# Five quads of edges made by matmuls per chunk instead of four, in a two-layer graph network kernel

## The chip, the cores and the metric

The kernel runs on one core of one Trainium2 chip. The metric is the device time of the whole program in microseconds (us), from the first to the last instruction with what lies around it. The kernel before takes 10507.17 us (median of 3 runs, 10503.2 to 10507.66).

## The reference

There are 12500 nodes with 16 features and 412500 edges, sorted by target. Each edge has a source node, a target node, an edge attribute of 16 numbers, a relation (of 90) and a type (of 8). Two layers run one after the other, each followed by a residual and a layer norm:

```python
# layer 0: a 16x16 matrix per relation, scaled by a scalar score of source, edge attribute and target
W_rel = jnp.matmul(w_comp, V).reshape(90, 16, 16)
h_src = h[src]
e = jnp.concatenate([h_src @ Ws.T, he @ Ws.T, h[dst] @ Ws.T], axis=1) @ Wa.T
msg = jnp.einsum('ei,eio->eo', h_src, W_rel[rel_type]) * e
h_out = jax.ops.segment_sum(msg, dst, num_segments=n_nodes)
...
# layer 1: a 16x16 matrix per type, then a GRU cell on the summed messages
A = edge_emb[edge_type].reshape(-1, 16, 16)
msg = jnp.einsum('emh,eh->em', A, features[edge_src])
m = jax.ops.segment_sum(msg, edge_dst, num_segments=N_NODES)
...
h_new = (1.0 - z) * n + z * features
```

So each layer needs, for each edge, one of 90 (or 8) matrices applied to the features of the source node, and then sums over runs of edges with one target.

## The kernel before, in words

The edges lie as 128 rows (one for each partition) of 3224 columns. A column is one edge for each partition, 128 edges. The columns are worked off in 52 chunks of 62 columns (`CHUNK`), in layer 0 and again in layer 1. A transformed source row (17 numbers in layer 0, 16 in layer 1) is had in one of two ways:

- By table. Ahead of the edge loop of a layer the products of all nodes with all matrices are written to a table in device memory. `gather` (L513 to L520) then fetches, with one indirect DMA for each column issued by GpSimd (POOL), the 128 rows that the column's edges name. The first `own` columns of a chunk come this way.
- By products. The last `share` columns of a chunk are made with matmuls. They are split into quads of 4 columns (`QUADS` = 4 of them; in layer 0 the first is of 2 columns, whose source rows were fetched ahead of the loop, hence `KNOWN`), and a quad into two duos of 2 columns. For each quad TensorE (PE) spreads the keys of its edges over the partitions (`spread_quad`, L666), ScalarE (ACT) makes one-hot matrices of them (`one_hot`, L874 to L882; in layer 1 VectorE does two of the eight blocks, `rest_one_hot`, L1215), PE multiplies them with the nodes' features in 8 blocks of 3 bf16 parts (L690, 48 matmuls in a duo) and with the relation or type matrices (L700), and VectorE (DVE) picks and sums (`make_rows`, L1193 to L1207).

With widths 2, 4, 4, 4 layer 0 has `share` 14 and `own` 48. With 4, 4, 4, 4 layer 1 has `share` 16 and `own` 46.

The order on each engine is written out by hand, two chunks to a pass of a hardware loop. `chunk_by_products` is PE's order: it spreads the next quad's keys, then multiplies the two duos of this one. `chunk_rows` is DVE's. While PE multiplies chunk n+1, DVE finishes chunk n between its duos (`with_quad`): scores of the edges at quad 0, the weighing of the messages at quad 1, and running sums along the columns (`scan`, 32 in layer 0, 16 in layer 1), spread over the quads by `SCAN_WITH`. The scan with k = 15 (layer 0) or the last one (layer 1) frees the buffer of gathered rows: only then may POOL issue the gathers of chunk n+2. ACT stores the finished sums by DMA. When a layer's chunks are done, rows are fetched for each node and the layer norm follows.

## Time and profile before

| | us |
|---|---|
| median of the runs | 10507.17 |
| the profiled execution's own time | 10507.66 |
| its span, first to last instruction | 10505.9 |
| PE busy, share of the span | 46% |
| POOL busy | 48% |
| ACT, DVE busy | 33%, 33% |
| mean granted clock of PE | 0.663 |

A granted clock of 1 is 2.4 GHz and one of 0.5 is 1.2 GHz. No engine is busy for half of the time. The profiled execution and the median differ by 0.5 us, so the rows below stand for the runs.

### The profile page before, as it was taken

What the parts mean: (1) busy time and instruction counts of PE and PEld (TensorE: products, weight loads), DVE (VectorE), ACT (ScalarE), POOL (GpSimd) and SP (SyncE); (2) the same over time, 40 slices, a digit from 0 to 9 for tenths busy, and PEclk for the clock granted to TensorE, in tenths of its full rate; (3) what the DMA queues carried; (4) which work ended last, traced back from release to release, by engine and by line L of the source; (5) the groups of instructions that cost most, each with busy time, mean ns of one, the idle gap of its engine ahead of it and who ended that gap; (6) DMA issues with size and microseconds to landing.
All of it is one profiled execution on the core that took longest, in us unless ns stands there. A gap on an engine that the chain in (4) does not pass through costs nothing.

```text
span 10505.9 us, 112976 instructions
## 1 busy us (share of the span) xinstructions
PE 4838.7 (46%) x42173; PEld 3805.2 (36%) x42173; DVE 3442.0 (33%) x7996; ACT 3487.1 (33%) x4281; POOL 5028.8 (48%) x5301
## 2 busy tenths in 40 slices
PE   2444444444444444444434455445554455544554
PEld 0143333333333333333323444334443344433443
DVE  2343333333333333333422333223332233322333
ACT  2432333332233333233323333333333333333333
POOL 5535544445554444555354444444444444444444
PEclk6566666666666666666656677666666666666665
DMA  4500111011011011101110111011110111101111
GB/s 148 198 17 21 22 22 22 18 22 22 20 22 22 18 22 22 22 20 22 29 33 8 10 10 10 8 10 10 10 10 8 10 10 10 10 8 10 10 10 11
DMA packets 663670, 248.36 MB, mean 24 GB/s; under 512 B 539840, under 2 KB 636985, under 8 KB 662966
## 3 DMA queue, kind: packets, MB, share of 16 engines
q0 software_dynamic: 169440, 48.05, 4.9%
q10 hardware_dynamic: 421870, 84.39, 4.5%
q1 hardware_dynamic: 72296, 115.06, 3.2%
q8 instruction: 40, 0.66, 0.0%
q14 instruction: 24, 0.20, 0.0%
HBM read 81.76 MB, written 164.99 MB: 23 GB/s over the span
## 4 chain that ended last, share of the span: by engine, by line
issue 42%; PE 37%; another core or an unknown queue 12%; ACT 5%; DVE 2%; DMA 1%; ACTq 0%; SPq 0%; POOL 0%; DVEq 0%; POOLq 0%
PE ps_table L690 30%; PE ps_table L700 4%; ACT hot_key L874 4%; PE ps_misc L666 2%; DMA relation_table<-scanned 1%; ACT hot_key L879 0%; ACT hot_type L875 0%; DVE scanned L1157 0%; PE ps_table L810 0%; PE ps_table L778 0%; ACT scanned L846 0%; ACTq L830 0%; PE ps_misc L765 0%; DVE source L1198 0%
## 5 line engine op out<-in xcount | busy, mean ns | idle before, releaser
L690 PE MATMUL ps_table<-node_parts,hot_key 128*128 128x192 bf16 (+1 forms) x34944 | 3957.3, 262 | 4750.8 <-issue 4739.8
L690 PEld LDWEIGHTS ps_table<-node_parts,hot_key 128*128 128x128 bf16 x34944 | 3132.8, 102 | 5449.7 <-issue 5393.4
L874 ACT ACTIVATE hot_key<-ps_misc,less_key 128x512 bf16<-128x512 f16 x2912 | 1722.1, 702 | 6482.0 <-PE ps_misc L666 3523.1
L518 POOL DMA_INDIRECT rows<-relation_table,idx x2496 | 2390.4, 958 | 2407.2 <-DVE scanned L1157 1652.0
L518 POOL DMA_INDIRECT rows<-type_table,idx x2392 | 2256.9, 944 | 2611.2 <-DVE scanned L1157 1865.8
L1193 DVE TENSOR_TENSOR picked<-ps_table,hot_tile 128x416 f32<-128x416 f32 x728 | 422.2, 580 | 5511.2 <-remote 2925.4
L879 ACT ACTIVATE hot_key<-hot_key,ones 128x3072 bf16<-128x3072 bf16 (+1 forms) x364 | 1172.6, 3221 | 11.8
L1198 DVE TENSOR_REDUCE source<-picked 128x32 f32<-128x416 f32 x728 | 625.9, 860 | 24.9
L1207 DVE TENSOR_REDUCE rows<-by_in 128x32 f32<-128x512 f32 (+1 forms) x780 | 547.9, 702 | 26.7
L1202 DVE TENSOR_TENSOR by_in<-ps_table,source 128x512 f32<-128x512 f32 (+1 forms) x728 | 513.7, 706 | 25.1
L1157 DVE TENSOR_TENSOR_SCAN scanned<-cont,scanned,rows 128x62 f32<-128x62 f32 x1664 | 419.0, 326 | 2.0
L700 PE MATMUL ps_table<-rel_mats,hot_type 90*128 90x272 bf16 x1872 | 331.9, 300 | 160.5 <-issue 131.1
L1215 DVE TENSOR_SCALAR hot_key<-hot_key 128x1024 bf16<-128x1024 bf16 x208 | 88.8, 427 | 937.0 <-ACT hot_type L875 913.5
L666 PE MATMUL ps_misc<-ident_f,match_cols 128*128 128x128 f16 x3016 | 298.3, 238 | 189.2 <-issue 135.2
L666 PEld LDWEIGHTS ps_misc<-ident_f,match_cols 128*128 128x128 f16 x3016 | 228.8, 106 | 246.1 <-issue 168.1
L700 PEld LDWEIGHTS ps_table<-rel_mats,hot_type 90*128 90x128 bf16 x1872 | 180.2, 100 | 277.0 <-issue 224.0
L875 ACT ACTIVATE hot_type<-ps_misc,less_type 96x512 bf16<-96x512 f16 (+1 forms) x364 | 257.2, 707 | 0.0
L518 POOL DMA_INDIRECT sums<-scanned,group_row x196 | 185.4, 946 | 121.6 <-issue 55.8
L1157 DVE TENSOR_TENSOR_SCAN scanned<-cont,scanned,he_dot 128x62 f32<-128x62 f32 x832 | 208.3, 324 | 0.0
L700 PE MATMUL ps_table<-type_mats,hot_type 96*128 96x256 bf16 x832 | 171.1, 286 | 29.1 <-issue 29.1
L529 POOL DMA_INDIRECT t_sb<-in_x,src_sb x104 | 98.6, 948 | 73.8 <-DMA dst_after<-in_dst 42.4
L638 PE MATMUL ps_table<-rel_stack,xT 128*128 128x510 bf16 x294 | 123.0, 548 | 0.0
(207 smaller groups left out, 1863.2 us busy)
## 6 DMA issues: line engine op xcount, KB each, us to landing
scanned<-scanned ACTq DMA_DIRECT2D x52, 992.0 KB
rows<-relation_table,idx POOLq DMA_INDIRECT x2496
rows<-type_table,idx POOLq DMA_INDIRECT x2392
relation_table<-scanned SPq DMA_DIRECT2D x50, 765.0 KB
relation_table<-t_buf SPq DMA_DIRECT2D x48, 765.0 KB
scanned<-scanned ACTq DMA_DIRECT2D x52, 496.0 KB
he<-in_edge_attr SPq DMA_DIRECT2D x52, 434.0 KB
type_table<-t_buf SPq DMA_DIRECT2D x14, 448.0 KB
```

The costliest lines, as they stand in the source:

```text
L518: pool.indirect_dma_start(out=rows[:, k, :], out_offset=None, in_=table, in_offset=bass.IndirectOffsetOnAxis(ap=index[:, k:k + 1], axis=0) ...
L666: last = pe.transpose(match_bank[:, k, c * P:(c + 1) * P], match_cols[:, parity, k, at:at + 1].to_broadcast([P, P]), ident_f16[:, :])
L690: pe.matmul(ps_table[duo][:, 0, t * BLOCK_W:t * BLOCK_W + width], hot_key[:, b, g, edges], node_parts[:, part, g:TILES:BLOCKS, :], start=( ...
L700: last = pe.matmul(ps_table[duo][:, 1 + t, 0:lay.outs * D], hot[:, edges], mats_part, start=(k == 0), stop=(k == len(lay.mats) - 1))
L874: act.activation(hot_key[:, b, g, :], match_bank[:, 0, :], ACT.Abs, bias=less_key[:, g:g + 1])
L875: act.activation(types, match_bank[own, 1, 0:lay.widths[q] * P], ACT.Abs, bias=less_type[own, lay.n:lay.n + 1]).then_inc(match_sb[lay.n], 1)
L879: last = act.activation(hot_key[:, b, 0:last_block, :], hot_key[:, b, 0:last_block, :], ACT.Relu, bias=ones[:, 0:1], scale=-1.0)
L1157: return dve.tensor_tensor_scan(scanned[:, h, :, at + f], cont[:, :], messages[:, :, f], scanned[:, 1 - h, CHUNK - 1, at + f:at + f + 1], ...
L1193: dve.tensor_tensor(picked[:, :, :, :], ps_table[duo][:, 0, 0:DUO * BLOCK_W].rearrange("p (t j f) -> p t j f", t=DUO, f=D), hot_tile[:, ha ...
L1198: dve.tensor_reduce(source[:, :, :], picked[:, :, :, :].rearrange("p t j f -> p t f j"), AX, ALU.add).then_inc(match_step[lay.n], 1)
L1202: dve.tensor_tensor(by_in[:, :, 0:lay.outs, :], ps_table[duo][:, 1:1 + DUO, 0:lay.outs * D].rearrange("p t (o i) -> p t o i", i=D), source ...
L1207: dve.tensor_reduce(lay.rows[:, half, lay.own + own:lay.own + own + DUO, 0:lay.outs], by_in[:, :, 0:lay.outs, :], AX, ALU.add).then_inc(ro ...
```

## The change

`QUADS` becomes 5 for both layers. The widths are then 2, 4, 4, 4, 4 in layer 0 (`share` 18, `own` 44) and five times 4 in layer 1 (`share` 20, `own` 42): in each chunk four columns fewer are gathered by POOL and four more are made by products. `SCAN_WITH` of layer 0 gets five entries, so that the 32 scans lie beside five quads. Buffers that are as wide as `share` grow.

```diff
-QUADS = (4, 4)
+QUADS = 5
...
-        self.quads = QUADS[n]
         self.strips, self.mats, self.outs, self.rows = strips, mats, outs, rows
-        self.widths = [DUO] * known + [QUAD] * (self.quads - known)
+        self.widths = [DUO] * known + [QUAD] * (QUADS - known)
         self.share = sum(self.widths)
         self.own = CHUNK - self.share
...
-        match_i = sb("match_i", [P, 2, SHARE], I32)
-        match_cols = sb("match_cols", [P, 2, 2, SHARE], F16)
-        hot_tile = sb("hot_tile", [P, 2, SHARE, BLOCK_TILES])
+        match_i = sb("match_i", [P, 2, QUADS * QUAD], I32)
+        match_cols = sb("match_cols", [P, 2, 2, QUADS * QUAD], F16)
+        hot_tile = sb("hot_tile", [P, 2, QUADS * QUAD, BLOCK_TILES])
...
-                for q in range(lay.quads):
-                    if lay.known <= q < lay.quads - 1:
+                for q in range(QUADS):
+                    if lay.known <= q < QUADS - 1:
                         spread_quad(lay, m, parity, q + 1)
...
-                    if q == lay.quads - 3 and not last:
+                    if q == QUADS - 3 and not last:
                         keys(lay, m + 1, 1 - parity, base)
...
-            SCAN_WITH = (range(0), range(8), range(8, 20), range(20, 2 * D))
+            SCAN_WITH = (range(0), range(4), range(4, 12), range(12, 24), range(24, 2 * D))
```

The other lines of the diff put `QUADS` where `lay.quads` stood, with the same meaning.

PE, in the loop of layer 0, from the end of a chunk's second quad on, before (L700 the matrices' products, L666 the spread of keys, L690 the one-hot products):

```order
L700 MATMUL ps_table<-rel_mats,hot_type 128x272 x6
L291 REGISTER_ALU
L666 MATMUL ps_misc<-ident_f,match_cols 128x128 x8
L291 REGISTER_ALU
L690 MATMUL ps_table<-node_parts,hot_key 128x208 x6
L690 MATMUL ps_table<-node_parts,hot_key 128x192 x18
L690 MATMUL ps_table<-node_parts,hot_key 128x208 x6
L690 MATMUL ps_table<-node_parts,hot_key 128x192 x18
L700 MATMUL ps_table<-rel_mats,hot_type 128x272 x6
L661 REGISTER_ALU
L291 REGISTER_ALU
L666 MATMUL ps_misc<-ident_f,match_cols 128x128 x2
```

And the same place after, where the line numbers are two lower:

```order
L698 MATMUL ps_table<-rel_mats,hot_type 128x272 x6
L289 REGISTER_ALU
L664 MATMUL ps_misc<-ident_f,match_cols 128x128 x8
L289 REGISTER_ALU
L688 MATMUL ps_table<-node_parts,hot_key 128x208 x6
L688 MATMUL ps_table<-node_parts,hot_key 128x192 x18
L688 MATMUL ps_table<-node_parts,hot_key 128x208 x6
L688 MATMUL ps_table<-node_parts,hot_key 128x192 x18
L698 MATMUL ps_table<-rel_mats,hot_type 128x272 x6
L289 REGISTER_ALU
L688 MATMUL ps_table<-node_parts,hot_key 128x208 x6
L688 MATMUL ps_table<-node_parts,hot_key 128x192 x18
```

Before, the spread of 2 columns for the coming chunk (`hot_known`) stands between the duos of this quad, the last but one of the chunk. After, the quad runs both duos without it; the small spread stands between the duos of the next quad, so that one more full quad (a spread of 8, two duos of 48 products, two groups of 6) lies in the chunk.

DVE, in the loop of layer 0, around the scans that free the gathered rows, before (quad 2):

```order
L1193 TENSOR_TENSOR picked<-ps_table,hot_tile 128x416
L1186 REGISTER_ALU
L1198 TENSOR_REDUCE source<-picked 128x32
L1186 REGISTER_ALU
L1202 TENSOR_TENSOR by_in<-ps_table,source 128x544
L1207 TENSOR_REDUCE rows<-by_in 128x34
L1157 SCALAR_TENSOR_TENSOR scanned<-cont,scanned,rows 128x62 x8
L1157 SCALAR_TENSOR_TENSOR scanned<-cont,scanned,he_dot 128x62 x4
```

And after (quad 3; the first rows named are again those of duo 0):

```order
L1191 TENSOR_TENSOR picked<-ps_table,hot_tile 128x416
L1184 REGISTER_ALU
L1196 TENSOR_REDUCE source<-picked 128x32
L1184 REGISTER_ALU
L1200 TENSOR_TENSOR by_in<-ps_table,source 128x544
L1205 TENSOR_REDUCE rows<-by_in 128x34
L1155 SCALAR_TENSOR_TENSOR scanned<-cont,scanned,rows 128x62 x4
L1155 SCALAR_TENSOR_TENSOR scanned<-cont,scanned,he_dot 128x62 x8
```

The last scans of `rows`, by which the buffer comes free, move from quad 2 of four to quad 3 of five, and stand behind four scans there instead of eight. On POOL nothing moves; the loop of layer 0 issues 88 gathers in a pass instead of 96, that of layer 1 84 instead of 92.

## Rows read from the trace of the kernel before

**Rows 1.** The page, groups of instructions: out<-in xcount | busy, mean ns | idle before, releaser.
```profile
L690 PE MATMUL ps_table<-node_parts,hot_key 128*128 128x192 bf16 (+1 forms) x34944 | 3957.3, 262 | 4750.8 <-issue 4739.8
...
L518 POOL DMA_INDIRECT rows<-relation_table,idx x2496 | 2390.4, 958 | 2407.2 <-DVE scanned L1157 1652.0
L518 POOL DMA_INDIRECT rows<-type_table,idx x2392 | 2256.9, 944 | 2611.2 <-DVE scanned L1157 1865.8
```
**Rows 2.** The page, the chain that ended last, by engine.
```profile
issue 42%; PE 37%; another core or an unknown queue 12%; ACT 5%; DVE 2%; DMA 1%; ACTq 0%; SPq 0%; POOL 0%; DVEq 0%; POOLq 0%
```
**Rows 3.** Timeline of POOL and PE, layer 0: start, length, what, idle before.
```profile
2080.23 0.96 POOL L518 DMA_INDIRECT rows<-relation_table,idx  x1 [31.82 <-DVE scanned L1157]
...
2080.49 4.20 PE L690 MATMUL ps_table<-node_parts,hot_key 128*128 128x208 bf16 x48
...
2124.56 0.32 PE L690 MATMUL ps_table<-node_parts,hot_key 128*128 128x192 bf16 x1 [2.48 <-issue]
2127.36 0.32 PE L690 MATMUL ps_table<-node_parts,hot_key 128*128 128x192 bf16 x1 [2.48 <-issue]
...
2139.27 0.95 POOL L518 DMA_INDIRECT rows<-relation_table,idx  x1 [0.30 <-issue]
...
2144.86 0.32 PE L690 MATMUL ps_table<-node_parts,hot_key 128*128 128x192 bf16 x1 [1.08 <-issue]
```
**Rows 4.** Stretches: start:end, length, busy (x instructions) by engine, PE's clock, DMA.
```profile
core 0: us, PE busy (x) PEld busy (x) DVE busy (x) ACT busy (x) POOL busy (x), PEclk, DMA share, GB/s
417.90:528.50 110.60, 18.58 (x73) 8.83 (x74) 0.00 (x0) 9.60 (x11) 73.45 (x78) 0.52 0.08 6
529.20:581.10 51.90, 50.45 (x570) 48.41 (x570) 39.54 (x73) 44.61 (x56) 2.84 (x3) 0.98 0.04 12
2057.60:2080.20 22.60, 21.88 (x238) 20.90 (x237) 21.17 (x48) 19.88 (x24) 0.00 (x0) 0.93 0.07 22
2085.20:2145.50 60.30, 11.76 (x50) 5.04 (x49) 5.77 (x16) 5.17 (x4) 41.87 (x44) 0.53 0.12 23
5191.70:5222.50 30.80, 30.49 (x334) 29.07 (x332) 27.29 (x58) 19.20 (x22) 0.00 (x0) 0.96 0.00 1
5569.80:5619.40 49.60, 49.60 (x600) 49.17 (x598) 37.66 (x77) 44.68 (x58) 1.21 (x2) 1.00 0.01 2
```
**Rows 5.** Timeline of POOL: the first gather of a chunk, in both layers.
```profile
2172.35 0.96 POOL L518 DMA_INDIRECT rows<-relation_table,idx  x1 [32.14 <-DVE scanned L1157]
...
8055.79 0.94 POOL L518 DMA_INDIRECT rows<-type_table,idx  x1 [36.52 <-DVE scanned L1157]
...
8149.58 0.94 POOL L518 DMA_INDIRECT rows<-type_table,idx  x1 [36.67 <-DVE scanned L1157]
```
**Rows 6.** Timeline of PE between quads: layer 0, then layer 1.
```profile
2069.12 0.61 PE L666 MATMUL ps_misc<-ident_f,match_cols 128*128 128x128 f16 x8
...
2080.05 0.61 PE L666 MATMUL ps_misc<-ident_f,match_cols 128*128 128x128 f16 x8
...
8034.58 0.61 PE L666 MATMUL ps_misc<-ident_f,match_cols 128*128 128x128 f16 x8
...
8043.55 0.61 PE L666 MATMUL ps_misc<-ident_f,match_cols 128*128 128x128 f16 x8
```
**Rows 7.** Timeline of ACT: one quad of layer 0, and the start of the next.
```profile
2069.86 4.73 ACT L874 ACTIVATE hot_key<-ps_misc,less_key 128x512 bf16<-128x512 f16 x8 [1.38 <-PE ps_misc L666]
2074.43 0.71 ACT L875 ACTIVATE hot_type<-ps_misc,less_type 90x512 bf16<-90x512 f16 x1
2075.16 3.71 ACT L879 ACTIVATE hot_key<-hot_key,ones 128x4096 bf16<-128x4096 bf16 x1
2078.78 0.71 ACT L882 ACTIVATE hot_type<-hot_type,ones 90x512 bf16<-90x512 bf16 x1
...
2080.78 4.73 ACT L874 ACTIVATE hot_key<-ps_misc,less_key 128x512 bf16<-128x512 f16 x8 [0.39 <-PE ps_misc L666]
```
**Rows 8.** Timeline of ACT: one quad of layer 1, and the wait ahead of it.
```profile
8035.31 4.73 ACT L874 ACTIVATE hot_key<-ps_misc,less_key 128x512 bf16<-128x512 f16 x8 [0.90 <-PE ps_misc L666]
```

## What the change was expected to do

> **What bounds the kernel now.** I read the page's groups of instructions first. PE's one-hot products are the costliest group, yet their idle time (4750.8 us) is larger than their busy time, and the trace shows nothing that PE waited for: it is all "issue" [rows 1]. In the chain that ended last, 42% of the span is that same "issue" and 37% PE, with POOL at 0% [rows 2]. So PE sets the end, and half of its time goes to something that is no semaphore.
>
> The timeline shows when. POOL starts the gathers of a chunk at 2080.23; a duo of 48 matmuls begun at 2080.49 still takes 4.20 us, and then PE falls to one matmul in 2.80 us, until some 5.6 us after the last gather begins (2139.27 to 2144.86) [rows 3]. The stretches put numbers on it. While gathers run PE gets through 50 matmuls in 60.3 us, at a granted clock of 0.53, and DVE and ACT are nearly idle behind it (5.77 and 5.17 us). Without gathers it does 238 in 22.6 us [rows 4]. I call the first state the crawl.
>
> Is the crawl tied to the gathers, or to a place in the program? Two chunks' worth of gathers in a row (417.9 to 528.5) let only 73 matmuls through, and the two chunks that follow without gathers run 570 in 51.9 us; layer 0's last chunk, which has none behind it, runs 334 in 30.8 us from end to end; the first chunks of layer 1 run 600 in 49.6 us while POOL waits [rows 4]. The crawl comes and goes with the gathers wherever they fall.
>
> Nobody needs the gathered rows in a hurry: POOL itself idles 31.8 to 32.1 us before each chunk's gathers in layer 0 and some 36.6 us in layer 1, waiting for the scan that frees the buffer [rows 3, 5]. The gathers cost time only because PE crawls meanwhile. A chunk's period is therefore gather time plus the time in which PE does the rest of the chunk at full speed. Layer 0: 2172.35 − 2080.23 = 92.12 us, that is 60.3 of gathers and 31.8 to 32.1 of waiting. Layer 1: 8149.58 − 8055.79 = 93.79, that is 57.1 and 36.7 [rows 3, 5].
>
> **What the change takes away.** Four gathers in each chunk of each layer. One gather's pitch is 0.944 us plus 0.30 us of issue (rows 1 and 3), 1.248 with what rounding leaves; 4 × 1.248 = 4.99 us. In layer 0 the mean is 958 ns because about one gather in a chunk is longer, which does not depend on their number. Since PE resumes a fixed 5.6 us after the last one begins [rows 3], the crawl is shorter by the same 4.99 us. In those 4.99 us PE would have done 4.99/2.80, about two matmuls, which now run at full speed for about 0.2 us.
>
> **What it adds.** One quad a chunk: 8 transposes, 96 one-hot products, and 12 (layer 0) or 4 (layer 1) matrix products; 116 or 108 matmuls. No gathers lie over it, so the gather-free rates hold.
> - Layer 0: 570 matmuls in 51.9 us is 0.091 us each, 334 in 30.8 us is 0.092 [rows 4]: 10.6 us for 116. From one spread to the next there are 10.93 us (2069.12 to 2080.05) [rows 6], but that gap holds the 2-column spread and its wait of about 1 us, which a chunk has once and which is not doubled. That leaves 9.9. ACT's own work for a quad is 4.73+0.71+3.71+0.71 = 9.86 us, and it waits 1.38 us for PE ahead of one quad and 0.39 ahead of the next [rows 7]; it is nearly as long as PE's, so it is the floor. I take 10.2, between the two and nearer to the spread's.
> - Layer 1: 8043.55 − 8034.58 = 8.97 us from spread to spread [rows 6]; by the rate 600 in 49.6 us, 108 matmuls take 8.93 [rows 4]. ACT waits 0.90 for PE there [rows 8], so PE is the longer one. I take 9.0.
> - DVE gets two duos more. It was busy 21.17 of 22.6 us beside PE in layer 0 [rows 4], but those hold the scores and most scans of a chunk, which do not grow; the new scan table thins them out. Even with a chunk's scores and scans laid on its duos, DVE took 27.29 us for six duos while PE took 30.49 [rows 4]: 4.5 us a duo at most against PE's 5.1. The added quad gives it slack. If it were late, the end of a quad's products would wait on it; I count nothing.
>
> **What it moves.** The scan that frees the gathered rows comes one quad later in layer 0 and stands behind four scans instead of eight there. This shifts where in the chunk the crawl falls, not how long it lasts: whatever PE does in the 5 us before the crawl begins it need not do behind it. In layer 1 the place among the quads stays. I count nothing for both; the cover is that the crawl's length hangs only on the gathers, and if that fails it is the first or third rival below. The loop stage alone changes; the 104 rows fetched ahead, the tables, the node stages keep their counts.
>
> **The sum.** Layer 0: 10.2 − 4.99 + 0.2 = +5.4 us a chunk, 52 chunks, +281. Layer 1: 9.0 − 4.99 + 0.2 = +4.2, 52 chunks, +219. Each of the 52 sets of gathers and of the 52 chunks of products stands once in the chain, the two sets issued at the layer's start too, so no chunk is left out. Together +500 on the profiled execution's own 10507.66, or the median's 10507.17, which is the same: 11007 us, 4.8% slower.
>
> **Bounds.** Low: the added quad costs only ACT's floor, 9.86 in layer 0 and, with ACT's wait of 0.90 taken off 8.97, 8.1 in layer 1. 52 × (4.87 + 3.1) = 414: 10922. High: the quad costs its full 10.93 in layer 0, in layer 1 as much as I found by the spreads for layer 0, 9.9, and 0.4 go for work out of the crawl. 52 × (6.34 + 5.31) = 606: 11113.
>
> **Rivals.**
> 1. *The crawl is bound to the code, not to the gathers.* The added quad then costs 10.2 and 9.0, and fewer gathers give nothing: 52 × 19.2 = +998, 11506 us. For it: in the loop the crawl does fall on the same duo of each chunk. Against: the gather-free chunks [rows 4].
> 2. *The other side: POOL is the pace and PE has room.* If PE's "issue" idle of 4740 us were room that more matmuls could fill, the quad would cost nothing and the period would shrink with the gathers: 104 × 4.99 = −519, 9989 us. The place is the gather window of every chunk. It decides if the added 116 matmuls can pass within the 60 us of gathers on top of the 50. For it: POOL is the busiest engine and PE is idle through half of the window. Against: only 73 matmuls passed in 110.6 us although their one-hot inputs lay ready [rows 4], and POOL waits a third of each period for DVE, which waits for PE.
> 3. *A longer loop costs PE at its back edge.* Layer 1's loop pass grows from 864 matmuls and 864 weight loads to 1080 and 1080. The trace shows no stall there now: first gathers in successive chunks wait 36.52 and 36.67 us [rows 5], one of them with the back edge in it. The nearest row for PE without supply is the 5.6 us that it takes to resume after gathers. One such stall in each of 25 passes is 140 us; half of it as a middle case gives 11077, all of it 11147. Code that PE runs for the first time went at full speed (600 in 49.6 us) [rows 4], which speaks against.
>
> The Trainium skill ("Runtime: NRT & Kernel Launch", section on instruction fetch mechanics) gives PE's instruction memory as 2048 instructions, refilled in blocks by a DMA queue of its own, and says that a taken branch to a target outside the window stalls. By it layer 1's pass would go from inside that size (1728) to outside (2160), which is this third rival; and a supply that comes by DMA would fit a crawl that lasts as long as the gathers do. No row of this trace shows the fetches themselves.
>
> **How the numbers follow.** The sum has a chance of 0.86. Rival 1 gets 0.03, rival 2 0.05, rival 3 0.05 and no change 0.01. The predicted time is 11007. The range takes in the bounds, with 8 us cut at the lower end, since that end needs every term at its limit, and most of rival 3: 10930 to 11130. A measurement of this kernel tells about 0.2% from no change. Faster: 0.05, the second rival. Same: 0.01. Slower: 0.94.
>
> **What would show it.** Right: in the profile after, POOL's wait before a chunk's first gather is about 42 us in layer 0 and 46 in layer 1; the periods are about 97.5 and 98; the gather windows still show one matmul in 2.8 us and end about 5 us after the last gather; PE's busy time rises by about a quarter of its products while the idle "issue" time of those products falls by about 5 us a chunk. Wrong: periods shorter than before with as many matmuls (rival 2), a crawl as long as before or one in a stretch without gathers (rival 1), waits that differ by several us between odd and even chunks in layer 1 (rival 3), DVE named ahead of PE's products (the slack was none), or an added quad that takes well over 11 us.

## The result

The changed kernel takes 10948.7 us (median of 4 runs, 10932.45 to 10951.68) against 10507.42 us for the kernel before in the same comparison: a ratio of 1.0418, 95% interval 1.0399 to 1.0436. The forecast was 11007, range 10930 to 11130. The time grew by 441 us where the sum said 500.

The page of the changed kernel, the lines that answer to [rows 1] and [rows 2], and the queue that brings instructions:

```profile
L688 PE MATMUL ps_table<-node_parts,hot_key 128*128 128x192 bf16 (+1 forms) x44928 | 4668.7, 260 | 2775.8 <-issue 2770.1
L516 POOL DMA_INDIRECT rows<-type_table,idx x2184 | 2065.5, 946 | 3093.1 <-DVE scanned L1155 2418.3
L516 POOL DMA_INDIRECT rows<-relation_table,idx x2288 | 2229.8, 975 | 2674.8 <-DVE scanned L1155 1982.2
...
q8 instruction: 511, 8.37, 0.3%
...
PE 48%; issue 42%; ACT 4%; another core or an unknown queue 4%; DMA 1%; DVE 1%; ACTq 0%; SPq 0%; POOL 0%; DVEq 0%; POOLq 0%
```

PE still sets the end and POOL waits longer than before for DVE's scan. Nothing moved to another bound. PE's idle time in all, the span less its busy time, fell from 5667 to 5151 us, 5.0 us a chunk, as forecast. The "issue" time of the one-hot products alone fell by 1970 us, because the crawl now lies in part on other matmuls. Two things are new. The mean gather of layer 0 went from 958 to 975 ns. And the instruction queue carried 511 packets; on the page before it carried 40 (`q8 instruction: 40, 0.66, 0.0%`). From 1000 to 4750 us of the kernel before, with a crawl in every chunk, that queue brings not one packet. So the crawl is not PE waiting for instructions that come by DMA, which the prediction thought would fit.

The timeline of the changed kernel: layer 0 first (it answers to [rows 3] and [rows 5]), then layer 1, where the two PE rows are the first spread and the first duo of a loop pass:

```profile
2028.00 1.92 POOL L516 DMA_INDIRECT rows<-relation_table,idx  x1 [38.77 <-DVE scanned L1155]
...
2087.83 0.27 PE L664 MATMUL ps_misc<-ident_f,match_cols 128*128 128x128 f16 x1 [1.14 <-issue]
...
2123.24 1.91 POOL L516 DMA_INDIRECT rows<-relation_table,idx  x1 [39.40 <-DVE scanned L1155]
...
7517.21 0.94 POOL L516 DMA_INDIRECT rows<-type_table,idx  x1 [54.17 <-DVE scanned L1155]
7615.25 0.95 POOL L516 DMA_INDIRECT rows<-type_table,idx  x1 [45.83 <-DVE scanned L1155]
...
7684.78 1.03 PE L664 MATMUL ps_misc<-ident_f,match_cols 128*128 128x128 f16 x8 [2.83 <-issue]
7685.60 6.70 PE L688 MATMUL ps_table<-node_parts,hot_key 128*128 128x208 bf16 x48
...
7717.91 0.94 POOL L516 DMA_INDIRECT rows<-type_table,idx  x1 [50.45 <-DVE scanned L1155]
7814.44 0.95 POOL L516 DMA_INDIRECT rows<-type_table,idx  x1 [44.32 <-DVE scanned L1155]
```

Two differences from the forecast are to be seen. Layer 0's wait is 38.8 to 39.4 us and not 42, and its period here 95.2, not 97.5 (94.2 over 44 chunks). Layer 1's waits are uneven from chunk to chunk, and at 7684.78, in a stretch without gathers, PE stands still for 2.83 us ahead of the spread and then takes 6.70 us for a duo that takes 4.20 elsewhere. Such idle times are 2.5 to 5.5 us long and come once in two chunks. Layer 1's chunks now take about 100 us each (two chunks from 7517.21 to 7717.91), not 98: 102.7 and 97.8 in turn, as means over the layer.

Stretches of the changed kernel in layer 0 (start:end, length, busy and count by engine, clock, DMA), to be held against [rows 4]: the crawl, the stretch without gathers, and the first 8.5 us after the release of POOL:

```profile
2033.80:2087.50 53.70, 12.11 (x63) 5.58 (x61) 4.82 (x12) 5.16 (x4) 37.96 (x40) 0.57 0.13 26
2088.00:2123.20 35.20, 32.95 (x344) 30.94 (x344) 28.07 (x57) 28.72 (x34) 0.00 (x0) 0.88 0.05 16
2028.00:2036.50 8.50, 8.44 (x99) 7.96 (x96) 3.90 (x9) 8.05 (x13) 6.67 (x7) 1.00 0.06 7
```

The last line is the surprise: 99 matmuls still pass at a granted clock of 1.00 (2.4 GHz) while the gathers have long begun. Before, the same stretch lasted about 5.9 us with 61 to 71 matmuls. I cut the successive periods of layer 0 at the first gather, at the first idle "issue" time of PE and at PE's resumption. Means of three periods in us:

| layer 0, a chunk | full speed after the first gather | crawl | full speed without gathers | period |
|---|---|---|---|---|
| before | 5.9 | 58.5 | 27.8 | 92.2 |
| after | 8.7 | 51.2 | 34.4 | 94.3 |
| difference | +2.7 | −7.3 | +6.6 | +2.0 |

So the products added 9.3 us (the forecast said 10.2 and 0.2), and the crawl shrank by 7.3 us (the forecast said 4.99). DVE's last scan of layer 0 ends at 5351.1 instead of 5238.5, +113 us of the profiled execution's +424; the other +311 come after it, in layer 1. The forecast had +281 and +219. The total came out near, and inside the range, because the two errors have opposite signs. That is luck.

### The profile page after: what moved, and what is told of

It is laid out like the page before. It is cut to its first block, busy times and chain, and to the rows that moved or that the text cites. A ratio compares the mean times of both kernels' runs of the same rounds, so it can differ in the third digit from the quotient of the medians.

```text
span 10930.1 us, 139324 instructions
## 1 busy us (share of the span) xinstructions
PE 5779.2 (53%) x53821; PEld 4786.9 (44%) x53821; DVE 4059.6 (37%) x8932; ACT 4413.2 (40%) x5373; POOL 4678.1 (43%) x4885
## 4 chain that ended last, share of the span: by engine, by line
PE 48%; issue 42%; ACT 4%; another core or an unknown queue 4%; DMA 1%; DVE 1%; ACTq 0%; SPq 0%; POOL 0%; DVEq 0%; POOLq 0%
PE ps_table L688 39%; PE ps_table L698 5%; PE ps_misc L664 3%; ACT hot_key L872 2%; DMA relation_table<-scanned 1%; ACT hot_type L873 0%; ACT scanned L844 0%; PE ps_table L808 0%; ACTq L828 0%; PE ps_misc L763 0%; DVE scanned L1155 0%; PE ps_table L776 0%; ACT hot_key L877 0%; PE ps_hist L763 0%
## 5 line engine op out<-in xcount | busy, mean ns | idle before, releaser
L688 PE MATMUL ps_table<-node_parts,hot_key 128*128 128x192 bf16 (+1 forms) x44928 | 4668.7, 260 | 2775.8 <-issue 2770.1
L688 PEld LDWEIGHTS ps_table<-node_parts,hot_key 128*128 128x128 bf16 x44928 | 4005.6, 102 | 3362.3 <-issue 3284.4
L872 ACT ACTIVATE hot_key<-ps_misc,less_key 128x512 bf16<-128x512 f16 x3744 | 2216.7, 703 | 5980.5 <-remote 4455.5
L516 POOL DMA_INDIRECT rows<-type_table,idx x2184 | 2065.5, 946 | 3093.1 <-DVE scanned L1155 2418.3
L516 POOL DMA_INDIRECT rows<-relation_table,idx x2288 | 2229.8, 975 | 2674.8 <-DVE scanned L1155 1982.2
L1191 DVE TENSOR_TENSOR picked<-ps_table,hot_tile 128x416 f32<-128x416 f32 x936 | 542.3, 579 | 5272.2 <-remote 4725.4
L877 ACT ACTIVATE hot_key<-hot_key,ones 128x3072 bf16<-128x3072 bf16 (+1 forms) x468 | 1513.9, 3235 | 15.3
L1196 DVE TENSOR_REDUCE source<-picked 128x32 f32<-128x416 f32 x936 | 806.6, 862 | 32.1
L1205 DVE TENSOR_REDUCE rows<-by_in 128x32 f32<-128x512 f32 (+1 forms) x988 | 694.2, 703 | 33.8
L1200 DVE TENSOR_TENSOR by_in<-ps_table,source 128x512 f32<-128x512 f32 (+1 forms) x936 | 660.9, 706 | 32.2
L698 PE MATMUL ps_table<-type_mats,hot_type 96*128 96x256 bf16 x1040 | 210.5, 282 | 37.7 <-issue 37.6
```

The lines of the kernel that those rows point to most:

```text
L516: pool.indirect_dma_start(out=rows[:, k, :], out_offset=None, in_=table, in_offset=bass.IndirectOffsetOnAxis(ap=index[:, k:k + 1], axis=0) ...
L688: pe.matmul(ps_table[duo][:, 0, t * BLOCK_W:t * BLOCK_W + width], hot_key[:, b, g, edges], node_parts[:, part, g:TILES:BLOCKS, :], start=( ...
L698: last = pe.matmul(ps_table[duo][:, 1 + t, 0:lay.outs * D], hot[:, edges], mats_part, start=(k == 0), stop=(k == len(lay.mats) - 1))
L872: act.activation(hot_key[:, b, g, :], match_bank[:, 0, :], ACT.Abs, bias=less_key[:, g:g + 1])
L877: last = act.activation(hot_key[:, b, 0:last_block, :], hot_key[:, b, 0:last_block, :], ACT.Relu, bias=ones[:, 0:1], scale=-1.0)
L1191: dve.tensor_tensor(picked[:, :, :, :], ps_table[duo][:, 0, 0:DUO * BLOCK_W].rearrange("p (t j f) -> p t j f", t=DUO, f=D), hot_tile[:, ha ...
```

## Experiments

Three more chips were used: the second for one layer at a time, four gathers fewer and three quads; the third for the changed kernel again, the loops written out and `scan_place`; the fourth for the rest. Periods given as means are over 44 chunks of a layer, its first and last ones left out. The kernel before takes 10560, 10557 and 10555 us there, and each ratio is against runs on the same chip.

### One layer at a time, and the changed kernel again

```diff
-QUADS = (4, 4)
+QUADS = (5, 4)    # only0, with the scan table of five entries
+QUADS = (4, 5)    # only1
```

> Five quads in layer 0 alone (layer 1 keeps four, 46 gathers). The trace after the change shows layer 0 ending about 110 us later than before and layer 1 taking about 315 us more. If the two layers are independent, this kernel takes 10507 + 110, about 10620 us. The sum of the prediction had 281 us for this layer: 10788. If the layers share something (size of the whole program, for one), it lies elsewhere.

> Five quads in layer 1 alone. Independent layers: 10507 + 315 to 330, about 10830 us, with waits of POOL that alternate between chunks as in the trace after the change. The prediction's sum without a stall at the loop's back edge had 219: 10726.

> The changed kernel again, unaltered, beside the three that follow, since times differ by about half a per cent between chips. Expected within 0.5% of 10949 us, and 4 to 5% above the kernel before.

Measured: layer 0 alone 10737.16 us, ratio 1.0169 (1.0152 to 1.0186), +177. Layer 1 alone 10932.2, ratio 1.0353 (1.0336 to 1.037), +372. The changed kernel 11106.21, ratio 1.0519 (1.0501 to 1.0536), +549, which is the sum of the two, if from another chip. The layers are independent. All three are dearer than expected from the first chip (+110, +315 to 330, and within 0.5% of 10949): the price of the change is 5.2% on the third chip and 4.2% on the first, each outside the other's interval, so the size depends on the chip too. The shares are as on the first chip: layer 0 costs less than forecast, layer 1 more. The timeline of the changed kernel on the third chip, layer 1:

```profile
7181.59 1.03 PE L664 MATMUL ps_misc<-ident_f,match_cols 128*128 128x128 f16 x8 [5.42 <-issue]
7182.41 5.97 PE L688 MATMUL ps_table<-node_parts,hot_key 128*128 128x208 bf16 x48
...
7214.00 0.95 POOL L516 DMA_INDIRECT rows<-type_table,idx  x1 [54.15 <-DVE scanned L1155]
7312.45 0.95 POOL L516 DMA_INDIRECT rows<-type_table,idx  x1 [46.23 <-DVE scanned L1155]
7418.79 0.95 POOL L516 DMA_INDIRECT rows<-type_table,idx  x1 [54.12 <-DVE scanned L1155]
```

The periods are 98.45 and 106.34, the waits 46 and 54, in turn. Two chunks are one pass of the loop, and the 5.42 us stand where the pass begins.

Where does that jump lie? With four quads in layer 1 the first spread of a pass comes in the gather window: 8.5 us after the chunk's first gather in the kernel before, and 14.0 us after it in `only0`, where layer 1 is unchanged. With five it comes 74.0 us after it (7181.59, first gather at 7107.62), 22.7 us after the last gather, since the added quad stands between the release of POOL and the jump. The rows are of `before`, then of `only0`:

```profile
7024.29 0.94 POOL L518 DMA_INDIRECT rows<-type_table,idx  x1 [37.02 <-DVE scanned L1157]
7032.76 0.33 PE L666 MATMUL ps_misc<-ident_f,match_cols 128*128 128x128 f16 x3 [0.88 <-issue]
...
7031.49 0.94 POOL L518 DMA_INDIRECT rows<-type_table,idx  x1 [38.09 <-DVE scanned L1157]
7045.53 0.82 PE L666 MATMUL ps_misc<-ident_f,match_cols 128*128 128x128 f16 x6 [4.39 <-issue]
```

In `only0` the instruction queue carries 142 packets from 6000 to 9000 us, in layer 1, and in the kernel before none. So there even the unchanged pass is fetched anew and PE stands 4.39 us at its jump, but within the crawl, and the period stays 94.7 us, as in the kernels with four quads in layer 1 on the other two chips (94.6, 94.7). Why the same pass is fetched in one kernel and not in the other stays open.

### The loops of PE written out

```diff
-            with pe.Fori(1, PAIRS - 1) as i:
+            for i in range(1, PAIRS - 1):
```

(both layers' loops of PE; `unroll01` in the changed kernel, `unroll_before` in the kernel before)

> The changed kernel with TensorE's loops over chunks written out in both layers, so that no branch is taken there. Theory: in layer 1 a pass of the loop no longer stays in TensorE's instruction memory and the jump back costs a stall (5.4 us of idle and what the slow clock takes behind it, seen in the trace of the kernel with five quads in layer 1 alone). Written out, layer 1 saves 3 to 9 us in each of 25 passes: 75 to 225 us less than the changed kernel; POOL's waits in layer 1 no longer alternate and lie near 45 to 46 us. Rival: the stall is one of streaming instructions from device memory at all, loop or not: no change.

> The kernel before with TensorE's loops over chunks written out in both layers, so that all its instructions have to be fetched, as those of the changed kernel are. If fetching alone changes how long TensorE runs on after the gathers begin (the 8.4 us of layer 0), it shows here too: layer 0 faster by 50 to 150 us. If fetching costs time, slower. If neither, the same within 0.3%.

Measured: the changed kernel written out takes 10916.58 us, ratio 1.034 (1.0323 to 1.0357), 190 us less than the changed kernel on the same chip. The kernel before written out takes 10555.3, ratio 0.9998 (0.9988 to 1.0007): no change. Timeline of the changed kernel with the loops written out, layer 1:

```profile
7257.30 0.61 PE L664 MATMUL ps_misc<-ident_f,match_cols 128*128 128x128 f16 x8
...
7269.62 0.94 POOL L516 DMA_INDIRECT rows<-type_table,idx  x1 [46.32 <-DVE scanned L1155]
7368.41 0.94 POOL L516 DMA_INDIRECT rows<-type_table,idx  x1 [46.66 <-DVE scanned L1155]
7465.83 0.94 POOL L516 DMA_INDIRECT rows<-type_table,idx  x1 [45.30 <-DVE scanned L1155]
```

The alternation is gone, the wait is the forecast's 46 and the period its 98 (98.79, 97.42). The back edge (the jump at the end of a pass) costs 2 × (102.25 − 98.21) = 8.1 us a pass by the mean periods. From the first gather of layer 1 to its last period the loop takes 187 us less written out, 7.8 in each of 24 passes, and layer 0's periods are the same in both (95.5). By the rows: 5.42 of idle time, 1.77 in the slow duo (5.97 for 4.20) and 0.42 in the spread, 7.6. Fetching alone does not hurt: written out, the two kernels bring 419 and 327 packets through the instruction queue, and the second, which brought 40 as a loop, loses nothing that shows.

The Trainium skill ("Runtime: NRT & Kernel Launch", section on instruction fetch mechanics) says that a taken branch to a target outside the window forces a fetch before execution goes on. The trace of the changed kernel agrees as far as it shows: PE stands 5.42 us idle at the jump of layer 1. The section puts the window at two blocks. The trace of the kernel before does not bear that out for PE: there it jumps back over 1728 matmuls and weight loads in layer 1 and the queue brings nothing, so the measurement decides. The same section names such stalls as one reason for full unrolling. Here that gained 190 us for the changed kernel and nothing (0.9998) for the kernel before.

### Four gathers fewer, the products as before

```diff
-                    gather(..., layers[0].own, rows0_in[h])
+                    gather(..., layers[0].own - (0 if isinstance(i, int) else 4), rows0_in[h])
```

(likewise in layer 1, and DVE's wait counts accordingly)

> The kernel before with four quads, and from the third chunk of each layer on with 44 and 42 gathers instead of 48 and 46; the last four gathered columns keep the rows of an earlier chunk, so four columns a chunk are left out of the work. It tells what fewer gathers are worth alone. If the crawl lasts as long as the gathers do: 100 chunks x 4.8 to 5.0 us less, about 10015 us. If the crawl is tied to the code: 10507.

Measured: 10005.48 us, ratio 0.9475 (0.946 to 0.9491), −555 us. Timeline of POOL, layer 0:

```profile
2001.03 0.96 POOL L518 DMA_INDIRECT rows<-relation_table,idx  x1 [32.17 <-DVE scanned L1157]
2087.59 0.96 POOL L518 DMA_INDIRECT rows<-relation_table,idx  x1 [31.01 <-DVE scanned L1157]
2175.57 0.96 POOL L518 DMA_INDIRECT rows<-relation_table,idx  x1 [33.21 <-DVE scanned L1157]
```

The waits of layer 0 stay where [rows 3] and [rows 5] have them, and its period falls to 86.6 and 88.0. The gain is 5.5 us for four gathers (555 over 100 chunks; the first two sets of a layer keep their number), but the layers differ. On the same chip a period of layer 0 with four quads and all gathers is 92.15 us (`only1`) and becomes 87.03, which is 5.1 less, the four pitches of 4.99 and hardly more. One of layer 1 is 94.71 (`only0`) and becomes 88.75, 6.0 less; 1.0 of it is POOL's wait, which falls from 37.6 to 36.6. The four columns are left out of the work here, as in the next two kernels columns or their indexing are.

### Hardly any gathers, and rows by plain DMAs

```diff
+                    gather(..., layers[0].own - (0 if isinstance(i, int) else 40), rows0_in[h])   # few_gathers, both layers
...
+                for k in range(layers[0].own):                                                     # plain_sp, layer 0, on SyncE
+                    sp.dma_start(rows0[:, h, k, :], table0[k * P:(k + 1) * P, :]).then_inc(rows0_in[h], 16)
```

> The kernel before, with 8 and 6 gathers a chunk from the third chunk of each layer on instead of 48 and 46; 40 gathered columns a chunk are left out and keep old rows. If the crawl is there only while gathers run, a period is what TensorE needs for its 356 or 432 matmuls at full speed and a little more, about 36 and 38 us: near 4900 us in all, granted clock near 1. If something else makes TensorE crawl, its one matmul in 2.8 us stays in each chunk and the time stays above 9000.

> The kernel before with the gathers of layer 0 (by GpSimd, indirect) replaced by as many plain DMAs of the same size (128 rows of 17 numbers each) from SyncE's queue; they fetch fixed rows, so the indexing of layer 0 is left out. Layer 1 is unchanged. Theory A: the crawl comes from GpSimd's making of descriptors. Then TensorE does not crawl in layer 0, whose periods fall to 34 to 60 us: 1700 to 3000 us less. Theory B: it comes from many small transfers as such. Then TensorE crawls while these run, too, and layer 0's period stays above 80 us.

Measured: few gathers 5181.9 us, ratio 0.4909 (0.49 to 0.4919), at a mean granted clock of 0.87; the periods are 38.9 and 40.6 us, so the time is 280 us above what was expected. Plain DMAs in layer 0: 7474.27 us, ratio 0.7081 (0.7067 to 0.7096), 3081 us less, a little more than the 3000 of theory A. The stretches of the kernel with few gathers, in layer 0 and layer 1:

```profile
1500.00:2500.00 1000.00, 875.96 (x9181) 795.96 (x9179) 792.10 (x1778) 762.66 (x900) 199.50 (x208) 0.94 0.14 41
3500.00:4500.00 1000.00, 939.81 (x10654) 905.85 (x10651) 728.59 (x1560) 803.96 (x988) 140.31 (x149) 0.96 0.18 14
```

And one of the kernel with plain DMAs, in layer 0, with all of its 48 transfers a chunk:

```profile
700.00:1700.00 1000.00, 955.92 (x10923) 909.98 (x10921) 942.16 (x2113) 906.84 (x1074) 0.00 (x0) 1.00 0.28 60
```

With the same number of rows coming in a chunk, and more bytes a second (60 GB/s against 21), PE runs 10923 matmuls in 1000 us at the full clock. A stretch of the kernel before, as long and in the same layer:

```profile
1500.00:2500.00 1000.00, 458.33 (x3912) 354.50 (x3911) 341.32 (x759) 326.29 (x385) 499.68 (x521) 0.66 0.10 21
```

It holds 3912. So the crawl comes with the indirect DMAs that GpSimd issues; it is not the traffic into the buffer, nor the number of transfers on any queue. Three things changed at once, though: who issues, whether the rows are indexed, and whether they are scattered in device memory or fixed. Which of them does it was not separated.

### Where the release of the gathered rows stands

```diff
-            SCAN_WITH = (range(0), range(4), range(4, 12), range(12, 24), range(24, 2 * D))
+            SCAN_WITH = (range(0), range(8), range(8, 20), range(20, 26), range(26, 2 * D))   # scan_place, in the changed kernel
...
-            SCAN_WITH = (range(0), range(8), range(8, 20), range(20, 2 * D))
+            SCAN_WITH = (range(0), range(12), range(12, 24), range(24, 2 * D))                # scan_before, in the kernel before
```

> The changed kernel with the scans of layer 0 placed so that the gathered rows come free at quad 2 of five, behind eight scans and ahead of four, as in the kernel before. In the changed kernel TensorE runs at full speed for 8.4 to 8.7 us (about 99 matmuls) after the first gather of a chunk in layer 0, against 5.4 to 6.6 us (65 to 75) before. If the scans that run beside the first gather do that (it takes 1.92 us there instead of 0.96), the stretch falls back to 5.4 to 6.6 us and the kernel is 1 to 3 us a chunk slower, 50 to 150 us. If it is something else, no change within 20 us.

> The kernel before, four quads, with the scans of layer 0 spread so that, as in the changed kernel, eight scans of weighted messages (2.0 us) follow the one that frees the gathered rows, instead of four. If these eight are why the first gather takes 1.92 us and TensorE runs on at full speed for 8.4 us in the changed kernel, both show here, and layer 0 gains 1.5 to 3 us a chunk: 75 to 150 us less than before. If they have nothing to do with it: the same within 0.3%.

Measured: `scan_place`, the rows freed at quad 2 as before, behind eight scans and with four behind: 11312.44 us, ratio 1.0714 (1.0696 to 1.0732), 206 us more than the changed kernel, where 50 to 150 were expected. `scan_before`, the release with eight scans behind it as in the changed kernel: 10521.64, ratio 0.9968 (0.9956 to 0.9981), −33.5, less than half of the 75 expected at least, but clear of no change. Timeline of `scan_place`, layer 0, PE at the beginning of a pass and POOL:

```profile
2093.92 0.96 POOL L516 DMA_INDIRECT rows<-relation_table,idx  x1 [42.82 <-DVE scanned L1155]
...
2168.60 1.32 PE L698 MATMUL ps_table<-rel_mats,hot_known 90*128 90x272 bf16 x6 [2.04 <-issue]
2169.71 0.31 PE L664 MATMUL ps_misc<-ident_f,match_cols 128*128 128x128 f16 x1
2172.69 0.93 PE L664 MATMUL ps_misc<-ident_f,match_cols 128*128 128x128 f16 x7 [2.66 <-issue]
2173.41 5.31 PE L688 MATMUL ps_table<-node_parts,hot_key 128*128 128x208 bf16 x48
...
2195.44 0.95 POOL L516 DMA_INDIRECT rows<-relation_table,idx  x1 [46.75 <-DVE scanned L1155]
```

Here is the back edge of layer 0. With the release a quad earlier the crawl ends earlier, the end of the pass lies in the stretch without gathers, and PE stands 2.04 and 2.66 us at it; the periods here are 101.5 and 96.9, and 102.3 and 97.2 in turn as means. In the changed kernel the same matmuls fall into the crawl (the row at 2087.83 above is among the last of it), where a stall adds nothing that shows: its periods are 95.6 and 95.4 in turn. The alternation is worth 5.1 us in each of 24 passes, some 123 of the 206 us. The chunk without the back edge is still 1.7 us longer than the changed kernel's 95.5, some 86 us over 50 chunks. That the alternation is the jump is read from its place and its idle times; `scan_place` was not run with its loop written out. After the first gather PE runs on for only 2.9 to 4.0 us, with 29 to 43 matmuls, before its first idle time, less than the 5.4 to 6.6 us expected. What the scans behind the release do alone is to be seen in the timeline of `scan_before`:

```profile
2075.34 1.92 POOL L518 DMA_INDIRECT rows<-relation_table,idx  x1 [30.76 <-DVE scanned L1157]
2166.81 1.92 POOL L518 DMA_INDIRECT rows<-relation_table,idx  x1 [30.72 <-DVE scanned L1157]
```

The first gather takes 1.92 us, as in the changed kernel, instead of 0.96. PE goes on at full speed for 7.7 to 8.5 us with 86 to 96 matmuls (the kernel before with its loops written out, on the third chip: 5.4 us, 60), and the period is 91.5 instead of 92.1. So the eight scans behind the release do lengthen the full-speed stretch, but most of it is given back: the gathers take 0.5 us longer, and POOL's wait shrinks by 1.1 us only. It is worth 33.5 us with four quads, and not the whole error of layer 0 (104 us on the second chip: 281 forecast, 177 found).

### Fewer quads

```diff
-QUADS = (4, 4)
+QUADS = (3, 3)    # three
+QUADS = (2, 3)    # two_three
```

(with the scans over three or two quads, and a wait of DVE for the keys that the shorter loop needs; in `two_three` PE's spreads for the next chunk are also moved, as there is no third quad to hold them)

> Three quads in both layers (2, 4, 4 and 4, 4, 4 columns by products, 52 and 50 gathers): the change turned round. By the prediction's terms a quad less and four gathers more give 5.4 us a chunk in layer 0 and 4.2 in layer 1: about 10007 us. If layer 0's small loss in the result (about 2 us a chunk) is the true price of a quad there, 10507 - 110 - 219, about 10180. If four quads are the turning point of the two, slower than 10507.

> Two quads in layer 0 (2 and 4 columns by products, 56 gathered) and three in layer 1 (50 gathered). By the prediction's terms layer 0 gains a further 4 to 5 us a chunk on the kernel with three quads each, which took 0.952 of the kernel before: 0.928 to 0.935. Rival: with so little left at full speed VectorE's own chain between two sets of gathers sets the pace (POOL waited only 17 us of 86 in layer 0 with three quads), and it is 0.94 to 0.955.

Measured: three quads in both layers 10054.49 us, ratio 0.9523 (0.9507 to 0.9539), 506 us less, which is the prediction's 500 turned round. It leaves nothing out and is faster than both kernels. Two and three: 10295.09, ratio 0.9753 (0.9737 to 0.9769), slower than three by 240 us, which neither side had expected. Timeline of POOL with three quads, two chunks of layer 0 and one of layer 1:

```profile
2045.59 3.82 POOL L518 DMA_INDIRECT rows<-relation_table,idx  x1 [16.52 <-issue]
2131.45 3.82 POOL L518 DMA_INDIRECT rows<-relation_table,idx  x1 [17.07 <-issue]
...
7561.30 0.94 POOL L518 DMA_INDIRECT rows<-type_table,idx  x1 [29.82 <-DVE scanned L1157]
```

The period of layer 0 is 85.9 us, POOL's wait 17. Here four more gathers cost less than the quad that they replace, by 6.3 us a chunk in layer 0 and by 2.9 in layer 1, where 5.4 and 4.2 were expected: again a sum that fits by two errors of opposite sign. With two quads the gathers of two chunks follow each other, and the pair takes 181.0 us (2054.33 to 2235.29). The timeline of that kernel, DVE and PE in layer 0, shows what PE waits for in it:

```profile
2109.44 3.93 DVE L1159 TENSOR_TENSOR_SCAN scanned<-cont,scanned,rows 128x62 f32<-128x62 f32 x16
...
2116.76 0.35 DVE L1159 TENSOR_TENSOR_SCAN scanned<-cont,scanned,he_dot 128x62 f32<-128x62 f32 x1 [1.74 <-issue]
2118.16 0.35 DVE L1159 TENSOR_TENSOR_SCAN scanned<-cont,scanned,he_dot 128x62 f32<-128x62 f32 x1 [1.05 <-issue]
...
2130.07 0.35 DVE L1159 TENSOR_TENSOR_SCAN scanned<-cont,scanned,he_dot 128x62 f32<-128x62 f32 x1 [1.05 <-issue]
...
2218.19 0.39 PE L666 MATMUL ps_misc<-ident_f,match_cols 128*128 128x128 f16 x2 [11.41 <-DVE hot_tile L1175]
```

DVE crawls as well: one scan in about 1.40 us (2116.76 to 2118.16), where it takes 0.24 each at full speed. After the gathers PE waits 11.41 us for DVE's keys. The work that should have followed at full speed stands in a row, from engine to engine, and POOL waits 35 us for the end of it. This is a reading of the timeline; the order of PE and DVE was not tried otherwise.

## Why the prediction was right or wrong

The measured time lies in the range, yet two steps on the way to it failed, with opposite signs. On the chip of the forecast, by the mean periods of its two traces:

| | forecast | found |
|---|---|---|
| layer 0, 52 chunks | +281 | +107 |
| layer 1 without the back edge, 52 chunks | +219 | +205 |
| layer 1's back edge, 24 passes | 0 | +118 |
| sum | +500 | +430 |

(The profiled execution grew by 424 us.)

- **The crawl belongs to the gathers.** Right. The rival that it was bound to the code fell: with 8 and 6 gathers a chunk the kernel takes 0.491 of its time. With plain DMAs it is gone in layer 0.
- **POOL is not the pace.** Right: more matmuls lengthened the period, and POOL waits more than before.
- **Four gathers are 4.99 us of crawl.** Right in layer 0 (5.1), a fifth too low in layer 1 (6.0). Why a period of layer 1 gains 1.0 us more than the pitches stays open. On average it is 5.5, some 57 us in all.
- **The added quad: 10.2 in layer 0, 9.0 in layer 1, and 0.2 of work out of the crawl.** Right in layer 0 on the second chip, where the two full-speed parts together grew by 10.5 us (`only0` against `only1`); on the first they grew by 9.3. In layer 1, written out and so without back edges, the period rose by 3.6 (94.6 to 98.2). With 6.0 for the gathers the quad costs 9.5 there, against 9.2.
- **DVE has slack.** Right for this change. In the chunk loops PE waited for DVE once, 29 us in an early chunk of layer 0, a chunk that is as long in the kernel before (126 and 123 us), and its weight loads some 8 us in all besides.
- **The place of the release counts nothing.** Wrong, and this is the step that failed in layer 0. The forecast was +5.4 a chunk; +3.4 was found on the second chip and +2.1 on the first. My cover was that the crawl's length hangs only on the number of gathers, and I named the first or third rival if that failed. It failed in another way. On the second chip the crawl shrank by 7.1 us (59.3 to 52.2) and not by 4.99: PE now runs on for 8.4 us after the first gather instead of 5.4 (on the first chip with 96 to 100 matmuls instead of 61 to 71). `scan_place`, on the third chip, tests the place in the changed kernel. With the release where it was, the chunk without the back edge takes 97.2 us, which is 5.1 above 92.1 and near the forecast's 5.4. So of the 2.0 us missing a chunk the place gives 1.7 and the gathers 0.1. The place is two things, the quad of the release and the number of scans behind it; the scans alone are worth 0.7 with four quads (`scan_before`), and how the rest divides with five is open. So is why the first chip gives 1.3 us a chunk less than the others.
- **A longer loop costs nothing at its back edge.** Wrong. The third rival, with a chance of 0.05, happened, and it came on top of the sum. The forecast gave it up to 140 us (one stall of 5.6 us in each of 25 passes). There are 118 on the first chip (102.7 against 97.8 in each of 24 passes) and 187 on the third; a duo at a lower speed follows each stall on both (6.70 and 5.97 us in the rows above, for 4.20). Two of my reasons against it were no evidence. Code that runs for the first time did go at full speed (`unroll_before` agrees), but such code is fetched in a line, and a jump is not. And POOL's waits of 36.52 and 36.67 us could not have shown a stall: with four quads the jump lies 8.5 us after the first gather, outside these waits. The added quad moved it out of the gather window, and the forecast did not ask where it would come to lie. By the size that the prediction takes from the Trainium skill only layer 1's pass would be too long; measured, layer 0's pass of 1888 matmuls and weight loads is fetched anew too (10 packets from 2049 to 2240 us, one pass, on the third chip), and in `only0` even that of 1728.
- **No change elsewhere.** Right: the two layers' prices add up to the whole, 177 + 372 = 549.

Corrected with the measured terms, layer 1 is 52 × (9.2 − 6.0) + 187 = 353, against 372 on the second chip. Layer 0 is 52 × (10.4 − 5.1 − 1.7) = 187, against 177.

## What to carry to other kernels

When one engine slows down because another issues, the time is the sum of a slow and a fast stretch: move work between them by its price in each, and check both directions. A column by products costs a quarter of 9 to 10.5 us, by a gather 1.3 to 1.5, so the profitable step was to three quads (0.952) and not to five, until the engines behind the slow stretch queue up for each other (two quads, 0.975). Before a hand-written loop gets longer, compare the instruction queue's packets on the page for a short and a long pass, look for one idle "issue" time per pass, and see whether the jump lies where the engine is slow anyway, and whether the change moves it from there.

## What the runs showed of the hardware

- While GpSimd issues indirect DMAs, not PE alone slows down. PE gets through one matmul with its weight load in 2.80 us [rows 3], DVE through one scan in 1.40 us. That is one instruction in 1.40 us on both. After a wait of 39.96 us DVE first ran seven other instructions, the sixteen scans of the row above and four more at full speed and then fell to the slow pace, as if a store of instructions were used up that fills at that pace. PE's 5.4 to 8.7 us at full speed after the first gather look the same. This is a reading of the timelines; no run tested it. If there is such a store, it is not filled by the DMA queue for instructions, which brings nothing while the kernel before crawls.
- Plain DMAs issued by SyncE, 48 a chunk, slow nothing: 10923 matmuls in 1000 us at a granted clock of 1.00.
- A pass of layer 1 with 1728 matmuls and weight loads is not fetched anew in the kernel before (40 packets for the whole program) and is in `only0` (142 packets in 3000 us). A pass of 2160 is fetched anew in every run that has one, and PE stands 2.5 to 5.5 us idle at the jump. Within the crawl such an idle time (4.39 us in `only0`) costs nothing that shows; outside it, 4.9 us a pass on the first chip and 7.8 on the third.
- The first gather after a release lasts until about the end of the train of scans behind it on DVE: 0.94 us in layer 1 and 0.96 with four scans behind, 1.92 with eight, 3.82 with sixteen.
- The same change costs 4.2% on one chip and 5.2% on another, although the kernel before differs by 0.5% between them. The idle time at the jump of layer 1 varied from 2.5 to 5.5 us on the first and from 5.1 to 5.5 on the third, but for its first two passes (2.5 and 3.0).
